# Setup of a residual kernel reordered: x turned first, phase chain first, coefficients on GpSimd, threshold codes last

**Profiler page.** One profiled execution on the slowest core, in us unless ns is written; L12 is line 12 of the kernel. 1 busy time (PEld: TensorE's weight loads), 2 busy tenths in 40 slices (PEclk: granted clock), 3 DMA queues, 4 the chain that ended last, 5 costly groups with the idle time before them and its releaser, 6 DMA issues.

```text
span 169.6 us, 2106 instructions
## 1 busy us (share of the span) xinstructions
PE 134.7 (79%) x699; PEld 108.8 (64%) x699; DVE 133.5 (79%) x244; ACT 63.6 (38%) x104; POOL 83.4 (49%) x91
## 2 busy tenths in 40 slices
PE   0287998419543999999966734999999999999991
PEld 0123117419533999999955734888888888888891
DVE  0599999999999999799999999999693334434441
ACT  0352216313471246276673644920611121111132
POOL 8077871999990099989997769920000000000000
PEclk9999999999965699999999995599999999999999
DMA  1599973029109346733730000000003221113333
GB/s 15 118 291 379 393 245 62 0 55 310 27 3 223 145 156 221 241 123 132 239 136 0 0 0 0 0 0 4 0 0 124 87 102 62 62 62 120 130 121 124
DMA packets 14587, 19.12 MB, mean 113 GB/s; under 512 B 5570, under 2 KB 5730, under 8 KB 14578
## 3 DMA queue, kind: packets, MB, share of 16 engines
q1 hardware_dynamic: 13006, 18.64, 33.1%
q10 hardware_dynamic: 1572, 0.36, 1.1%
HBM read 14.47 MB, written 4.54 MB: 112 GB/s over the span
## 4 chain that ended last, share of the span: by engine, by line
PE 54%; DVE 38%; issue 3%; DMA 3%; SPq 0%; DVEq 0%
PE psC L960 14%; PE psC L972 9%; PE psC L975 9%; PE psC L979 9%; DVE pm L497 3%; DVE xT L732 3%; DVE fU L497 3%; DVE nrm L725 3%; DVE quant L766 3%; DMA lns<-in_L_cond_scale_log_dram 3%; DVE quant L772 2%; DVE x_lo L787 2%; DVE quant L765 2%; DVE tU L678 2%; DVE w_in L780 2%
## 5 line engine op out<-in xcount | busy, mean ns | idle before, releaser
L960 PE MATMUL psC<-xT,toep 128*128 128x256 f32 (+3 forms) x256 | 41.6, 326 | 8.8 <-DVE xT L702 4.7
L960 PEld LDWEIGHTS psC<-xT,toep 128*128 128x128 f32 x256 | 39.2, 200 | 11.4 <-issue 5.2
L845 DVE SCALAR_TENSOR_TENSOR y_lo<-psC,gate,y_hi 128x512 fp32r<-128x512 f32 (+1 forms) x17 | 12.1, 718 | 23.6 <-ACT y_hi L478 23.6
L347 POOL TENSOR_TENSOR fU<-xT,mask 128x512 f32<-128x512 f32 x16 | 23.1, 1442 | 13.7 <-DVE xT L732 12.2
L972 PE MATMUL psC<-mt_hi,x_hi 128*128 128x512 f32 (+1 forms) x68 | 24.1, 397 | 0.0
L478 ACT ACTIVATE y_hi<-psC,gate 128x512 fp32r<-128x512 f32 (+1 forms) x17 | 11.0, 664 | 34.4 <-PE psC L979 34.1
L975 PE MATMUL psC<-mt_lo,x_hi 128*128 128x512 f32 (+1 forms) x68 | 23.6, 384 | 0.0
L354 POOL TENSOR_TENSOR tV<-fU 128x256 f32<-128x256 f32 x16 | 19.3, 1208 | 1.3
L453 ACT COPY toep<-hank 128x1024 f32<-128x1024 f32 x15 | 15.5, 1042 | 10.3 <-PE psC L960 10.3
L979 PE MATMUL psC<-mt_hi,x_lo 128*128 128x512 f32 (+1 forms) x68 | 17.2, 380 | 0.0
L972 PEld LDWEIGHTS psC<-mt_hi,x_hi 128*128 128x128 f32 x68 | 13.5, 201 | 2.7
(11 more groups left out here) (217 smaller groups left out, 236.5 us busy)
## 6 DMA issues: line engine op xcount, KB each, us to landing
hank<-kpad SPq DMA_DIRECT2D x16, 512.0 KB, 3.8
xrows<-in_x_dram SPq DMA_DIRECT2D x16, 256.0 KB, 8.3
out_dram<-osb SPq DMA_DIRECT2D x8, 256.0 KB, 2.4
out_dram<-quant SPq DMA_DIRECT2D x8, 256.0 KB, 2.4
w_in<-in_L_cond_weight_dram SPq DMA_DIRECT2D x1, 1024.0 KB, 8.3
wsel_dram<-wsel SPq DMA_DIRECT2D x1, 256.0 KB, 3.6
wrows<-wsel_dram SPq DMA_DIRECT2D x4, 64.0 KB, 2.4
lb<-in_L_cond_lora_B_dram ACTq DMA_DIRECT2D x1, 128.0 KB, 4.1
```

What stands on the lines that cost most here:

```text
L347: g.tensor_tensor(mtmp.rearrange("p (n h b) -> p n h b", h=2, b=GB), pair, mask2[:, :, :].rearrange("p c (g b) -> p (c g) b", b=GB).unsque ...
L845: v.scalar_tensor_tensor(y_lo[:, g % 4, part], psC[(g + step) % NB][:, part], gate[:, g:g + 1], y_hi[:, g % 4, part].bitcast(F32), ALU.mul ...
L960: last = m.matmul(psC[i % 4][:, o:o + n], toep[:, i % NSLOT, j, d * P:(d + 1) * P], xh[:, 0:n // GB, :], start=(d == 0), stop=(d == NC - 1 ...
```

**Starting point.**

| what | value |
|---|---|
| time, median of 3 runs | 170.99 us (170.77 to 171.09) |
| profiled execution, its own time, as its span | 169.6 us |
| busy over the span | TensorE 134.7, VectorE 133.5, GpSimd 83.4, ScalarE 63.6 us |
| VectorE busy, 54 to 80 us | 24.52 of 26.00 us |
| VectorE busy, 80 to 105 us | 24.76 of 25.00 us |
| last part of the factors (tU, L678) on VectorE | ends at 37.5 us |
| kernel matmuls L926 on TensorE | 1.86 us for each of two halves |
| evacuations of x on VectorE, L702 | 5, each 0.69 us |
| weight additions L329 on GpSimd | 5.65 us, from 31.55 us |
| second pass over gmat, L338, on GpSimd | 4.54 us, from 46.12 us |
| first convolution matmul L960 | 53.51 us |
| TensorE's granted clock, mean | 0.950 |

**Computes.**

```python
# x: (64, 32, 512), float32
# L0: SSM kernel K (32 x 512) from 64 complex modes per channel, then causal convolution, masked by length
dt = exp(log_dt); A = -exp(log_A_real) + 1j * A_imag; dtA = A * dt[:, None]
Ct = Cc * (exp(dtA) - 1.0) / A
K = 2.0 * einsum('hn,hnl->hl', Ct, exp(dtA[:, :, None] * arange(512))).real
x = x + (causal_conv(x, K) + x * D[:, None]) * mask(len_conv)
# L1: masked mean over time, 5-tap convolution over channels, sigmoid, scale
x = x + x * sigmoid(conv(mean(x, len_gate), conv_w))
# L2: weights plus low-rank delta, quantized by 63 thresholds of a 64-entry codebook
wg = (weight + lora_B @ lora_A * 0.5) / exp(scale_log)       # groups of 128
w_eff = straight_through(cb[searchsorted(thresholds, wg)], wg) * exp(scale_log) + delta
x = x + x @ w_eff.T
# L3: channel mix with one of 16 matrices per batch element
x = x + einsum('bct,bcd->bdt', x, weights[condition])
```

**Modification.** The loads of the parameters move from the queue of SyncE to that of ScalarE, and the codebook's load behind the low-rank factors; the weights are loaded behind x. TensorE turns the first eight groups of x ahead of the coefficients and the other eight ahead of the kernel matmuls, all in the four banks psC, and ScalarE evacuates all sixteen. TensorE turns the phases (row 3 of pp) as soon as they are there, and the decay (row 2) separately. VectorE takes over the powers, the magnitudes, tV and the product of sV with its magnitude from GpSimd, and GpSimd takes over the coefficients from VectorE. The cosine's argument is now made by ScalarE with an absolute value, in place of two passes on VectorE. The matrices of the threshold codes (scr, slot_rhs, over) come behind the factors. GpSimd's weight additions wait for the factors, and all five taps are built behind them.

```diff
-X_BEFORE_K, SIN_AT = 4, 0
-X_ON_DVE = (5, 7, 9, 12, 15)
+X_BEFORE_SIN_U, X_BEFORE_SIN_V, X_BEFORE_COEFS = 4, 8, 8
-EARLY_TAPS = 2
...
-        x_banks = (psX[0], psX[1], psC[0], psC[1])
+        x_banks = psC
...
             sp.dma_start(lns[:, 1:1 + N], bass.AP(log_A_real.tensor, 0, [[0, GB], [N, H], [1, N]])).then_inc(S["in_lns"], 16)
-            sp.dma_start(lns[:, 1 + N:].rearrange("p (t g) -> p t g", t=4),
-                         scale_log.rearrange("(t p) g k -> p t (g k)", p=P)).then_inc(S["in_lns"], 16)
             sp.dma_start(bim[:, :], bass.AP(A_imag.tensor, 0, [[0, GB], [N, H], [1, N]])).then_inc(S["in_imag"], 16)
             sp.dma_start(cin[:, :, :], bass.AP(C.tensor, 0, [[0, GB], [2 * N, H], [2, N], [1, 2]])).then_inc(S["in_c"], 16)
-            sp.dma_start(condi[:, :], bass.AP(cond.tensor, 0, [[0, NK], [1, B]])).then_inc(S["in_cond"], 16)
-            sp.dma_start(wall[:, :], cond_W.rearrange("k c d -> k (c d)")).then_inc(S["in_wall"], 16)
-            sp.dma_start(leni[:, 0, :], bass.AP(len_conv.tensor, 0, [[0, P], [1, B]])).then_inc(S["in_len"], 16)
-            sp.dma_start(leni[:, 1, :], bass.AP(len_gate.tensor, 0, [[0, P], [1, B]])).then_inc(S["in_len"], 16)
-            sp.dma_start(dcol[:, :], D.rearrange("(o h) -> o h", o=1)).then_inc(S["in_d"], 16)
             for g in range(NG):
                 sp.dma_start(xrows[:, g, :], x_rows[g]).then_inc(in_x[g], 16)
-                if g == 3:
-                    sp.dma_start(w_in[:, :, :], weight.rearrange("(t p) i -> p t i", p=P)).then_inc(S["in_w"], 16)
+            sp.dma_start(w_in[:, :, :], weight.rearrange("(t p) i -> p t i", p=P)).then_inc(S["in_w"], 16)
             sp.wait_ge(S["consts"], 1)
             sp.dma_start(kpad[:, L:PAD], zpad[:, :]).then_inc(S["pad_written"], 16)
 
...
-            pool.wait_ge(S["in_cw"], 16)
-            for k in range(EARLY_TAPS):
...
-            pool.wait_ge(S["par_ready"], 1)
-
-            g.tensor_tensor(tV[:, :, :], par[:, 3, :].unsqueeze(2).to_broadcast([P, H, RS]),
-                            ramp[:, 0:RS].unsqueeze(1).to_broadcast([P, H, RS]), ALU.mult).then_inc(S["tV_ready"], 1)
-            pows = [par[:, 2, :]]
-            for k in range(8):
-                link(g.tensor_tensor(sq[:, k, :], pows[k], pows[k], ALU.mult))
-                pows.append(sq[:, k, :])
-            for k in range(4):
-                w = 1 << k
-                link(g.tensor_tensor(magU[:, :, w:2 * w], magU[:, :, 0:w],
-                                     pows[5 + k].unsqueeze(2).to_broadcast([P, H, w]), ALU.mult))
-            for k in range(5):
-                w = 1 << k
-                last = g.tensor_tensor(magV[:, :, w:2 * w], magV[:, :, 0:w],
...
-            last.then_inc(S["mags"], 1)
-
-            pool.wait_ge(S["mags"], 1)
-            for k in range(2):
-                pool.wait_ge(S["sin_done"], k + 3)
-                hs = slice(k * H // 2, (k + 1) * H // 2)
-                g.tensor_tensor(sV[:, hs, :], sV[:, hs, :], magV[:, hs, :], ALU.mult).then_inc(S["kfac_v"], 1)
+            aa, bb = ex[0:H, 4, 1:1 + N], bim[0:H, :]
...
+            pool.wait_ge(S["trig_done"], 2)
+            link(g.tensor_tensor(q, pm[:, 6, :], pm[:, 6, :], ALU.mult))
...
+            pool.wait_ge(S["params"], 2)
+            g.tensor_tensor(pm[:, 15, :], ep, pm[:, 5, :], ALU.mult)
+            link(g.tensor_tensor(q, q, ep, ALU.mult))
+            link(g.tensor_scalar(q, q, 2.0, None, ALU.mult))
+            link(g.tensor_tensor(pm[:, 14, :], em, q, ALU.subtract))
+            g.tensor_tensor(aE, E, aa.unsqueeze(1).to_broadcast([H, 2, N]), ALU.mult)
...
+            pool.wait_ge(S["inv_ready"], 2)
+            link(g.tensor_tensor(G, G, pm[:, 10, :].unsqueeze(1).to_broadcast([H, 2, N]), ALU.mult))
...
+            g.tensor_tensor(pp[:, 0, N:], pm[:, 23, :], pm[:, 0, :], ALU.subtract)
+            g.tensor_tensor(pp[:, 1, 0:N], pm[:, 23, :], pm[:, 0, :], ALU.subtract)
+            link(g.tensor_tensor(pp[:, 0, 0:N], pm[:, 22, :], pm[:, 1, :], ALU.add))
+            g.tensor_scalar(pp[:, 1, N:], pp[:, 0, 0:N], -1.0, None, ALU.mult).then_inc(S["params"], 1)
+
+
+            pool.wait_ge(S["kfac"], 2)
             pool.wait_ge(S["in_w"], 16)
             pool.wait_ge(S["delta_sb"], 4)
             for t in range(4):
                 g.tensor_tensor(w_in[:, t, :], w_in[:, t, :], dlt[:, t, :], ALU.add).then_inc(S["raw_ready"], 1)
-            for k in range(EARLY_TAPS, TAPS):
+            pool.wait_ge(S["in_cw"], 16)
+            for k in range(TAPS):
                 band(k)
...
+            act.dma_start(lns[:, 1 + N:].rearrange("p (t g) -> p t g", t=4),
+                          scale_log.rearrange("(t p) g k -> p t (g k)", p=P)).then_inc(S["in_lns"], 16)
             act.dma_start(lns[:, 0:1], bass.AP(log_dt.tensor, 0, [[0, GB], [1, H], [1, 1]])).then_inc(S["in_lns"], 16)
-            act.dma_start(cb[:, :], bass.AP(codebook.tensor, 0, [[0, P], [1, NCODE]])).then_inc(S["in_cb"], 16)
             act.dma_start(lb[:, :, :], lora_B.rearrange("(t p) r -> p t r", p=P)).then_inc(S["in_lb"], 16)
             act.dma_start(la[:, :], lora_A).then_inc(S["in_la"], 16)
+            act.dma_start(cb[:, :], bass.AP(codebook.tensor, 0, [[0, P], [1, NCODE]])).then_inc(S["in_cb"], 16)
+            act.dma_start(condi[:, :], bass.AP(cond.tensor, 0, [[0, NK], [1, B]])).then_inc(S["in_cond"], 16)
+            act.dma_start(wall[:, :], cond_W.rearrange("k c d -> k (c d)")).then_inc(S["in_wall"], 16)
+            act.dma_start(dcol[:, :], D.rearrange("(o h) -> o h", o=1)).then_inc(S["in_d"], 16)
             act.dma_start(cwt[:, :], bass.AP(conv_w.tensor, 0, [[0, P], [1, TAPS]])).then_inc(S["in_cw"], 16)
+            act.dma_start(leni[:, 0, :], bass.AP(len_conv.tensor, 0, [[0, P], [1, B]])).then_inc(S["in_len"], 16)
+            act.dma_start(leni[:, 1, :], bass.AP(len_gate.tensor, 0, [[0, P], [1, B]])).then_inc(S["in_len"], 16)
...
-            act.wait_ge(S["lbT_done"], 1)
-            a.mul(lbT[:, :], psB[0:R, :], 0.5).then_inc(S["lbT_sb"], 1)
-
-            act.wait_ge(S["tanh_in"], 1)
-            a.activation(pm[:, 7, :], pm[:, 0, :], ACT.Tanh, scale=0.5).then_inc(S["tanh_done"], 1)
-            act.wait_ge(S["trig_in"], 1)
-            a.activation(pm[:, 6, :], pm[:, 4, :], ACT.Sin, scale=0.5).then_inc(S["trig_done"], 1)
-            a.activation(pm[:, 5, :], pm[:, 4, :], ACT.Sin).then_inc(S["trig_done"], 1)
...
+            act.wait_ge(S["lbT_done"], 1)
+            a.mul(lbT[:, :], psB[0:R, :], 0.5).then_inc(S["lbT_sb"], 1)
+            act.wait_ge(S["tanh_in"], 1)
+            a.activation(pm[:, 7, :], pm[:, 0, :], ACT.Tanh, scale=0.5).then_inc(S["tanh_done"], 1)
             delta_evac(0)
             delta_evac(1)
+            act.wait_ge(S["trig_in"], 1)
+            a.activation(pm[:, 6, :], pm[:, 4, :], ACT.Sin, scale=0.5).then_inc(S["trig_done"], 1)
+            a.activation(pm[:, 5, :], pm[:, 4, :], ACT.Sin).then_inc(S["trig_done"], 1)
             delta_evac(2)
             delta_evac(3)
             for i in range(2):
                 act.wait_ge(S["sel_done"], i + 1)
                 a.copy(wsel[:, i * 512:(i + 1) * 512], psX[i][0:B, :]).then_inc(S["sel_sb"], 1)
             act.wait_ge(S["consts"], 1)
-            for g in range(NG):
-                if g == SIN_AT:
-                    act.wait_ge(S["sinU_in"], 1)
-                    a.activation(sU[:, 0, :, :], fU[:, 0, :, :], ACT.Sin, bias=quarter_rad[:, 0:1],
-                                 scale=-TWO_PI).then_inc(S["sin_done"], 1)
-                    act.wait_ge(S["sinU_in"], 2)
-                    a.activation(sU[:, 1, :, :], fU[:, 1, :, :], ACT.Sin, scale=-TWO_PI).then_inc(S["sin_done"], 1)
-                    act.wait_ge(S["sinV_in"], 1)
-                    for k in range(2):
-                        hs = slice(k * H // 2, (k + 1) * H // 2)
-                        a.activation(sV[:, hs, :], fV[:, hs, :], ACT.Sin, bias=phase_rad[:, 0:1],
-                                     scale=-TWO_PI).then_inc(S["sin_done"], 1)
-                if g == X_BEFORE_K:
-                    kernels_out(0, psA)
-                    kernels_out(1, psB)
-                if g not in X_ON_DVE:
-                    x_evac(g)
+            for g in range(X_BEFORE_SIN_U):
+                x_evac(g)
+            act.wait_ge(S["sinU_in"], 1)
+            a.activation(fU[:, 0, :, :], fU[:, 1, :, :], ACT.Abs).then_inc(S["abs_done"], 1)
+            act.wait_ge(S["abs_done"], 1)
+            a.activation(sU[:, 0, :, :], fU[:, 0, :, :], ACT.Sin, bias=quarter_rad[:, 0:1], scale=-TWO_PI).then_inc(S["sin_done"], 1)
+            a.activation(sU[:, 1, :, :], fU[:, 1, :, :], ACT.Sin, scale=-TWO_PI).then_inc(S["sin_done"], 1)
+            for g in range(X_BEFORE_SIN_U, X_BEFORE_SIN_V):
+                x_evac(g)
+            act.wait_ge(S["sinV_in"], 1)
+            for k in range(2):
+                hs = slice(k * H // 2, (k + 1) * H // 2)
```

(189 more changed lines are left out.)

51 lines of the change are left out of this document (3 added, 48 removed).

**After the run.** Run time went up by 0.72%.

The changed kernel took 172.08 us (median of 4 runs, 171.58 to 172.30) against 170.94 us before (170.77 to 171.09): 1.0072 times, 95% interval 1.0051 to 1.0092. It is slower by 1.1 us; the forecast was 168.6 us. The profiled execution was the fastest of the four, 171.58 us of its own time at a span of 169.8 us, so the two profiled spans differ by only 0.2 us. The profile of before is of a longer execution than usual: in the 20 runs of the kernel before that were timed beside the experiments, on two chips, the time was 1.8 to 2.1 us above the span and the span 168.0 to 169.4 us, while the profiled span is 169.6.

The account below looks back on a forecast made before the run. VectorE was taken as always busy up to about 105 us, with TensorE's work behind that untouched. 171.0 us less 2.1 for three evacuations, and a little for gmat hitting fewer normalizations, gave 168.6 us; range 165.5 to 171.4.

Parts of the forecast that it names:

- the sum: Prediction's timeline to VectorE's first code comparison: 171.0 us less 2.1, and a little for fewer normalizations hit, gives 168.6 us.
- the collision with gmat: Between slots and comparison: the slots addition's 2.58 us and a normalization's 4.44 beside GpSimd's gmat passes, expected to stay.
- about 8.6 us: TensorE in setup: start of the four deltas, the first of its work, 34.5 us together, ahead of the slot matmul.
- The path to the slots: VectorE waits for TensorE's slot matmul until 43.1 us; the slots addition began at 43.54 before, so nothing gained there.
- the factors would end near 33.6 us: VectorE's factor work in setup, claimed to end 4 us before the present 37.5.
- The three evacuations between slots and comparison: On VectorE ahead of the first code comparison: their removal was claimed to gain 2.1 us.
- start gmat near 45 us: GpSimd: weight additions from near 33.6 us, 5.65 or less, then five bands, 6.6, then gmat near 45 us.
- Fewer normalizations held up: VectorE before the first comparison: gmat hits fewer normalizations, a little additional gain beyond the 2.1 us.
- The way to 172 us: Strongest slower case: late codebook and coefficients, gmat holding up comparisons and copies, TensorE slipping; 172 us, slower overall 0.16.
- Its third part: In the slower case: TensorE's order slips 3 us.

**Why the prediction was wrong.**

The forecast was 168.6 us, 2.4 less than before; measured were 172.08 us, 1.1 more. The main cause of the slower time is the new order of the loads: with the loads alone put back as they were, the changed kernel took 169.42 us for 172.08, and the kernel before 170.67; with the new loads alone, the kernel before took 175.14 us for 170.50. Reordering the work by itself gains, but gains little, since a collision on VectorE takes back over half of it. So two steps of the sum failed: it put the loads at nothing, which cost 2.66 us, and it kept the collision with gmat (GpSimd's two passes over the mixing matrices, 128 x 2048 elements each, beside which VectorE's instructions wait) at its size of before, which was 1.5 to 1.85 us too small.

1. The loads. That the codebook loads fifth and VectorE waits for it early was seen, but only as part of the way to a slower time, and the sum had no term for it. VectorE stood until 9.67 us for 6.11, and all it does next waits on that. Moving this one load back gave 1.1 us (0.8 with each time against its own measurement of before). Its issue came 1.7 us later (3.63 us for 1.93), and from there to its landing it took 6.0 us for 3.8. In the new order SyncE issues the first load of x at 2.74 us for 5.95; with only the codebook's load moved back, to 2.38 us, it still took 4.6 us to land, and 3.1 with all loads as before. That the loads of x stand in its way is likely by this, but no run moved them alone.

2. The other loads. Not seen at all: eleven loads issued by ScalarE keep ScalarE itself busy until 8.04 us and push its table load of 1.28 us behind them. TensorE's deltas (the low-rank products, its first long work), 8.34 us before, began at 10.10; the sum let them start at "about 8.6 us". With the loads as before they began at 8.37 us. In two other profiles with the same loads they began at 9.38 and 9.44 us, so some 0.7 us of it is that one execution. These loads cost the remaining 1.55 of 2.66 us. By which way is open in part: with the codebook moved back it was the landing of the low-rank factor lb, at 8.38 us for 6.57, that held the deltas, and not ScalarE's queue.

3. The path to the slots (the thresholds and codes that the comparison needs). The sum let VectorE wait for TensorE's slot matmul until 43.1 us. The slots were read at 43.85 us, but that this is near is luck: another engine set it. TensorE was free at 35.3 us and waited 4.42 us for VectorE. The x groups took 0.63 and then 0.50 us for 0.9, the D rows 2.0 for 3.6 and the kernel matmuls 2.2 for 3.7, since the rows of before that were used came from a stretch in which the same instructions ran at about half the rate. On VectorE, the threshold matrices behind the factors, which took no time in the sum, met GpSimd's four weight additions (34.16 to 39.12 us): a product of 63 x 63 elements took 1.28 us for 0.2, and the stretch from the last factor to `over`, the last of these matrices, was 5.6 us. Another 4.2 us of VectorE's own masks and copies follow, and 34.08 and these two make the 43.85 us. As VectorE set the slots, what the loads cost it passed on: with them as before the slots were read at 41.40 us.

4. That the factors would end near 33.6 us was nearly right (34.08 us), but the late loads were in it; with the loads put back they ended at 31.63 us. A gain that the sum did not name is in it too: before, six of the eight products of the factors took 1.37 to 1.48 us each beside GpSimd's products and weight additions, and 0.42 us each after, some 6 us less. The same additions then cost the threshold matrices about 3.5 us. No run took this collision apart.

5. The three evacuations between slots and comparison, 2.1 us, are gone, as forecast, but not all of them were a cost. The one at 46.16 us, which reads PSUM, ran in its usual 0.69 us beside the second gmat pass of before, while the normalization behind it could not run; it filled a wait. With gmat for one group, where there is no such wait, the stretch from the slots addition to the comparison was 3.6 us in the new order and 5.0 in the old, so they are worth 1.4 us there.

6. The collision with gmat. The sum let its 6.1 us stay and meet the same normalizations, or fewer of them. GpSimd was to start gmat near 45 us and started at 47.27, as the last normalization ran, so gmat met the comparison and the predicated copy and cost 3.2 and 4.1 us. The later start alone does not explain it: with the loads as before gmat began at 44.82 us, as forecast, but VectorE was earlier too, and the comparison at 45.33 took the same 4.50 us. With gmat for one of 16 groups the changed kernel took 6.66 us less, the kernel before 5.15 us less: 1.5 us more is lost in the new order, 1.85 with the loads as before (169.42 less 162.42 against 170.67 less 165.52). With each time taken against its own measurement of before, these are 1.2 and 1.7 us. Fewer normalizations held up were counted as a small gain; it was the reverse, with larger instructions held up.

The way to 172 us that the prediction named beside its forecast was near the truth: the late codebook and gmat holding up a comparison and its copy were both there. Its third part, an order of TensorE that slips by 3 us, was not: TensorE had 4.42 us to spare.

This collision is what the Trainium skill states on the page "SBUF — State Buffer", section "SBUF: two separate sides": VectorE and GpSimd share a pair of ports under an exclusive lock, which the first to start keeps for its whole instruction. By that rule each VectorE instruction that needs the pair waits for the pass in front of it, and the traces agree: the comparison ended 1.1 us and the copy 2.3 us behind a pass, which is about their free duration of 1.3 and 2.5 us.

The balance, from kernels with the loads and gmat taken out: the new order is worth 165.52 less 162.42, 3.1 us; the dearer collision takes back 1.85 us and the loads 2.66. That is 1.4 us slower, and must be, since it is 172.08 less 170.67 taken apart, two times that were not measured side by side; beside its own measurement of before the changed kernel was 1.1 us slower.

What stays open is the codebook's landing. It reached VectorE at 9.67 us in the profile of the changed kernel, and at 10.26 and 10.07 us in two others with the same place of its load, so it varies by 0.6 us between executions; why was not tried.

**What to carry to other kernels.**

The issue of a load costs the engine that issues it 0.4 to 1.3 us here; a queue on an engine that has early work of its own, and a table to load, is not free. A small input that a long chain needs first goes first, and large loads that start earlier on the other queue may be in its way, which was not run alone: the codebook's load took 3.1 us to land in one order and 6.0 in another. When work moves between VectorE and GpSimd, put both engines' SBUF passes side by side in time: a lead on VectorE ahead of a long GpSimd pass is no lead, and work that reads PSUM filled such a stretch here at no cost (0.69 us as ever). Price a moved instruction from a stretch like the one that it moves into, and not from where it stood.
